# Plain fetches and early weight splits at the start of grouped attention, and padding zeros only behind each expert's rows

**Profile.** One profiled execution on the slowest core, in us unless ns is written; L12 is line 12 of the kernel. 1 busy time (PEld: TensorE's weight loads), 2 busy tenths in 40 slices (PEclk: granted clock), 3 DMA queues, 4 the chain that ended last, 5 costly groups with the idle time before them and its releaser, 6 DMA issues. The chain is left out here.

```text
span 2572.6 us, 55234 instructions
## 1 busy us (share of the span) xinstructions
PE 2137.4 (83%) x14820; PEld 1843.1 (72%) x14820; DVE 1704.4 (66%) x4711; ACT 1150.7 (45%) x3713; POOL 1050.5 (41%) x1237
## 2 busy tenths in 40 slices
PE   5488888729999999179888888998888889379988
PEld 4366676618777788068878787887878888379977
DVE  5377777724666544177877787777778778476656
ACT  3011111004444444066656566666666666343322
POOL 3166666651111111466545445555555510230054
PEclk9677667759999999589999999999999999789989
DMA  9777776256555555523222222222222200533364
GB/s 314 286 276 278 273 266 248 99 171 182 170 171 169 179 182 175 160 48 54 50 50 54 49 50 49 53 46 49 54 55 51 54 18 18 170 110 114 114 194 138
DMA packets 220187, 337.08 MB, mean 131 GB/s; under 512 B 25403, under 2 KB 154043, under 8 KB 218811
## 3 DMA queue, kind: packets, MB, share of 16 engines
q1 hardware_dynamic: 164083, 238.84, 28.3%
q0 software_dynamic: 53504, 92.32, 15.2%
q10 hardware_dynamic: 2304, 2.36, 0.3%
HBM read 139.69 MB, written 193.74 MB: 130 GB/s over the span
## 5 line engine op out<-in xcount | busy, mean ns | idle before, releaser
L1814 ACT ACTIVATE ga_probs<-bank,ga_bias 128x128 f32<-128x128 f32 (+1 forms) x512 | 214.9, 434 | 240.9 <-DVE ga_bias L1953 240.7
L316 POOL DMA_INDIRECT first_rows_by_expert<-rf_rows,rf_idx x256 | 249.8, 976 | 81.3 <-issue 77.7
L453 PE MATMUL bank<-gu,fe_xT 128*128 x1152 | 263.0, 351 | 7.9 <-issue 7.4
L1583 POOL DMA_INDIRECT ga_even_sum<-first_results_by_expert,ga_places_now x128 | 224.3, 1752 | 63.7 <-issue 36.3
L453 PEld LDWEIGHTS bank<-gu,fe_xT 128*128 128x128 f32 x1152 | 181.2, 190 | 86.8 <-issue 86.6
L1676 PE MATMUL bank<-ga_kr,ga_q 128*128 128x128 f32 (+1 forms) x1024 | 212.2, 331 | 17.3 <-issue 12.2
L436 POOL COPY fe_weight<-fe_xb 128x1 f32 x288 | 54.6, 190 | 407.0 <-DMA fe_xb<-first_rows_by_expert 378.2
L531 DVE SCALAR_TENSOR_TENSOR fe_gated<-fe_silu,fe_weight,bank 128x96 f32<-128x96 f32 x288 | 90.5, 314 | 179.4 <-ACT fe_silu L505 125.3
L1822 ACT ACTIVATE ga_probs<-ga_probs,ga_rinv 128x128 f32<-128x128 f32 (+1 forms) x512 | 207.8, 467 | 0.0
L1583 POOL DMA_INDIRECT ga_odd_sum<-first_results_by_expert,ga_places_now x128 | 191.9, 1499 | 39.0 <-issue 36.9
L1360 POOL DMA_INDIRECT rows_by_expert<-ro_rows,ro_idx x64 | 64.6, 1009 | 321.9 <-DVE ro_idx L1336 307.2
(11 more groups left out here) (360 smaller groups left out, 6892.4 us busy)
## 6 DMA issues: line engine op xcount, KB each, us to landing
rows_by_expert<-zeros SPq DMA_DIRECT2D x8, 9472.0 KB, 35.9
fe_xb<-first_rows_by_expert SPq DMA_DIRECT2D x288, 144.0 KB, 2.1
first_results_by_expert<-fe_y SPq DMA_DIRECT2D x144, 256.0 KB, 2.4
ex_xb<-rows_by_expert SPq DMA_DIRECT2D x80, 128.0 KB, 2.0
results_by_expert<-ex_y SPq DMA_DIRECT2D x80, 128.0 KB, 1.7
gu<-in_gu SPq DMA_DIRECT2D x1, 6144.0 KB, 21.9
gu<-in_gu SPq DMA_DIRECT2D x4, 1408.0 KB, 11.0
la_xin<-in_x SPq DMA_DIRECT2D x16, 256.0 KB, 9.0
```

The source lines that it names most:

```text
L316: self.nc.gpsimd.indirect_dma_start(out=by_expert[:, :], out_offset=bass.IndirectOffsetOnAxis(ap=self.idx[:, b, k, s:s + 1], axis=0), in_= ...
L453: last = nc.tensor.matmul(gu_banks[b % 2][:, 0:GU0], xT[:, b % TURNED, k, :], w["gu"][:, bass.ds(e, 1), k, :], start=(k == 0), stop=(k == ...
L1583: nc.gpsimd.indirect_dma_start(out=sums[half][:, k], out_offset=None, in_=results_by_expert[:, :], in_offset=bass.IndirectOffsetOnAxis(ap= ...
L1814: last = nc.scalar.activation(probs[:, r, c], s[:, c], ACT.Exp, bias=bias[:, r, tile:tile + 1], accum_out=rsum[:, r, tile:tile + 1])
```

**Old kernel.**

- median of three runs: 2572.8 us
- profiled execution, its own time: 2574.29 us
- its span: 2572.6 us
- TensorE, VectorE, ScalarE, GpSimd busy: 83%, 66%, 45%, 41% of the span
- TensorE busy in the first three of 40 slices (64 us each): 5, 4, 8 tenths
- mean granted clock of TensorE, 0 to 600 us: 0.72 of full speed
- clears of `rows_by_expert`: 8 stores of 9472.0 KB
- last matmul of the first layer's experts, start of grouped attention: about 1036 us, 1038.65 us
- low splits on VectorE in grouped attention: wk, wq, wv, wo: 1.23, 4.43, 1.22, 4.42 us
- high splits on ScalarE: wk, wq, wv, wo: 1.04, 3.62, 1.04, 3.60 us
- one accumulating fetch on GpSimd: 1.53 us and 0.30 us of issue
- one rope of two heads on VectorE (three groups of instructions): 0.68, 1.41, 0.69 us
- last stage of experts: x stored, slots of the last tiles known, table of blocks ready: 2212.20, 2230.72, 2241.98 us

**Task.**

```python
def _L0_attn_ref(x, ...):              # linear attention, 16 heads of 16, decay by slopes, in blocks of 64
    scores = einsum('bhid,bhjd->bhij', qb, kb) * intra_decay
    o = scores @ vb + (qb * q_decay) @ S
    return concat(o) @ Wout + bout

def _L0_ffn_ref(x, ...):               # 32 experts, up to 8 of them for a token
    probs = softmax(x @ gate_weight.T)
    top_vals, top_idx = top_k(probs, 8)          # kept until their sum passes 0.8, then normalised
    for w_gu, w_d, ce in experts:
        g, u = split(x @ w_gu.T); acc += (silu(g) * u) @ w_d.T * ce

def _L1_attn_ref(x, ...):              # grouped attention, 16 query heads, 4 key heads of 128, rope, causal
    h = rmsnorm(x) * ln_weight
    q, k, v = rope(h @ q_project.T + q_bias), rope(h @ k_project.T + k_bias), h @ v_project.T + v_bias
    return softmax(q @ k.T * scale + mask) @ v @ o_project.T

def _L1_ffn_ref(x, ...):               # 16 experts, 2 for a token, and a shared one
    topk_w, topk_idx = top_k(softmax(x @ gate_w.T), 2)
    y = einsum('eti,eih,te->th', swiglu(x @ w_gate_up), w_down, combine)
    return y + swiglu(x @ shared_gate_up) @ shared_down

x = x + _L0_attn_ref(layernorm(x)); x = x + _L0_ffn_ref(layernorm(x))
x = x + _L1_attn_ref(layernorm(x)); x = x + _L1_ffn_ref(layernorm(x))
```

**Modification.** Grouped attention, step 0: the eight result rows of a token are fetched by plain indirect DMAs (no accumulation) into eight places in the tiles of q, kr and v, which are not in use yet, without waiting for x; VectorE adds them to x. The other steps accumulate as before. The high parts of all four weights are taken by ScalarE ahead of everything else, and the low parts of the first three by VectorE between its adds. The eight clears of `rows_by_expert` are gone: one tile is zeroed at its end in the first stage, and in the last layer SyncE stores a tile of zeros behind each of the 16 experts' rows, behind the loads of the weights in its queue, and waits for them before it loads the first block.

```diff
-REGION = NT * P
+REGION = NT * P + P
-ROWS = E1 * REGION + BLOCKS * P
-ZEROS = 2 * C
+ROWS = E1 * REGION + P

 # linear attention, SyncE
             next_weights(sp)
             load_behind(0, 2, 0)
-            clear(sp, 0)
-            clear(sp, 1)
             with sp.Fori(0, (STEPS - 4) // 2) as i:
                 for u in range(2):
                     load_behind(2 * i + u + 1, 2 * i + u + 3, 1 - u)
                     store(2 * i + u, u)
-                clear(sp, i + 2)
...
-                def clear(sp, step):
-                    sp.dma_start(parts[bass.ds(step * each, each)].rearrange("n p r -> p n r"),
-                                 zeros[:].unsqueeze(1).to_broadcast([P, each, ZEROS])).then_inc(zeroed, 16)
                 def loads(sp):
...
+                    sp.dma_start(sorted_x[E1 * REGION:ROWS], zeros[:, 0:C]).then_inc(rows_begun, 16)

 # grouped attention
+        first_parts = [*(q[:, i].rearrange("p r t -> p (r t)") for i in range(4)),
+                       *(kr[:, i:i + 2].rearrange("p r t -> p (r t)") for i in (0, 2)), *(v[:, j] for j in range(T))]
 # GpSimd
             def find(step):
...
-                pool.wait_ge(loaded, 16 * (step + 1))
+                if not isinstance(step, int) or step > 0:
+                    pool.wait_ge(loaded, 16 * (step + 1))
+            def gather_first():
+                for s in range(K0):
+                    for k in range(T):
+                        pool.sem_inc(apart, 1)
+                        nc.gpsimd.indirect_dma_start(
+                            out=first_parts[s][:, k * C:(k + 1) * C], out_offset=None, in_=results_by_expert[:, :],
+                            in_offset=bass.IndirectOffsetOnAxis(ap=places_now[:, k, s:s + 1], axis=0)).then_inc(fetched[s], 16)
-            for n in range(2):
-                find(n)
-                gather(n, range(K0 // 2))
-                join(n, n)
-                if n == 0:
-                    pool.wait_ge(weights_loaded, weights_value)
-                inverse_deviation(n)
+            find(0)
+            gather_first()
+            pool.wait_ge(weights_loaded, weights_value)
+            inverse_deviation(0)
+            find(1)
+            gather(1, range(K0 // 2))
+            join(1, 1)
+            inverse_deviation(1)
 # ScalarE
+            for i in range(len(high)):
+                take_high(i)
             act.wait_ge(weights_loaded, weights_value)
             copy_hT(None, 0)
-            take_high(0)
-            take_high(1)
             copy_raw(None, 1, 0, w["bk"], 0)
             copy_raw(None, 2, 1, w["bk"], 1)
             copy_raw(None, 3, 2, w["bq"], 0)
-            take_high(2)
             copy_raw(None, 4, 3, w["bq"], 1)
-            take_high(3)
 # VectorE
+            dve.wait_ge(loaded, 16)
+            for s in range(K0):
+                dve.wait_ge(fetched[s], 16 * T)
+                if s > 0:
+                    dve.wait_ge(summed, s)
+                so_far = (sums[0] if s == 0 else xin[:, 0])[:].rearrange("p j c -> p (j c)")
+                nc.vector.tensor_tensor(xin[:, 0].rearrange("p j c -> p (j c)"), so_far, first_parts[s],
+                                        ALU.add).then_inc(summed if s < K0 - 1 else joined, 1)
+                if s % 2 and s // 2 < 3:
+                    take_low(s // 2)
             dve.wait_ge(weights_loaded, weights_value)
             statistics(0, 0)
             normalise(0, 0)
             low_hT(0, proj_banks[0])
-            take_low(0)
-            take_low(1)
...
-            take_low(2)

 # experts of the last layer, SyncE
         load_rest(sp)
+        sp.wait_ge(zeros_set, 1)
+        sp.wait_ge(ends_ready, 1)
+        for e in range(E1):
+            row = sp.value_load(end_rows[0:1, e:e + 1], min_val=0, max_val=E1 * REGION - P)
+            sp.dma_start(sorted_x[bass.ds(row, P), :], zeros[:]).then_inc(padded, 16)
+        sp.wait_ge(padded, 16 * E1)
         sp.wait_ge(table_ready, 1)
         sp.wait_ge(routing.scattered, 16 * K1 * NT)
 # VectorE, make_table
             dve.wait_ge(routing.ranks_read, LAST + 2)
+            nc.vector.tensor_scalar(end_rows[:], routing.next_slot[:], -1.0, None, ALU.add).then_inc(ends_ready, 1)
...
+            chain.add(nc.vector.tensor_scalar(table[:, :, 0], begin[:], float(E1 * REGION), None, ALU.min))
```

More of the change, by code:

```diff
@@ L318, in scatter, with first_experts @@
                 in_=self.rows[:, b, k], in_offset=None).then_inc(self.scattered[b], 16)
-def first_experts(nc, ctx, banks, w, weights_loaded, down_loaded, zeroed, routing, rows_by_expert, results_by_expert,
+def first_experts(nc, ctx, banks, w, weights_loaded, down_loaded, routing, rows_by_expert, results_by_expert,
                   results_at, zeros, used, used_later):
@@ L390, in pad @@
             row = queue.value_load(end_rows[0:1, e:e + 1], min_val=0, max_val=E0 * REGION0 - P)
-            queue.dma_start(rows_by_expert[bass.ds(row, P), :], zeros[:, 0:WIDTH]).then_inc(padded[odd], 16)
+            queue.dma_start(rows_by_expert[bass.ds(row, P), :], zeros[:]).then_inc(padded[odd], 16)
     @block.sync
@@ L423, in _ @@
             sp.wait_ge(y_stored[r], 16 * len(range(r, BLOCKS0 // 2, PAIRS)))
-        sp.wait_ge(zeroed, 16 * (NT // 4))
     @block.gpsimd
@@ L624, in lightning_phase @@
 def lightning_phase(nc, banks, w, weights_loaded, weights_value, next_weights, src, dst, used, routing, xout, rows_by_expert,
-                    rows_begun, clear):
+                    rows_begun):
     T = 2
@@ L788, in _ @@
             add_bias(0, 1)
-            pool.wait_ge(rows_begun, 32)
+            pool.wait_ge(rows_begun, 16 * 3)
             for t in range(PEELED):
@@ L1429, in grouped_phase @@
         wk, wq, wv, wo = zip(high, low)
+        first_parts = [*(q[:, i].rearrange("p r t -> p (r t)") for i in range(4)),
+                       *(kr[:, i:i + 2].rearrange("p r t -> p (r t)") for i in (0, 2)), *(v[:, j] for j in range(T))]
+        assert len(first_parts) == K0 and HKV * HD == T * C == 2 * TOK
         proj_banks, score_banks, pt_banks, attn_banks = banks[0:2], banks[2:4], banks[4:6], banks[6:8]
@@ L1435, in grouped_phase @@
         gathered = [[sem(f"gathered_{half}_{k}") for k in range(T)] for half in range(2)]
+        fetched = [sem(f"first_fetched_{s}") for s in range(K0)]
+        summed = sem("first_summed")
         joined = sem("joined")
@@ L1578, in gather @@
                             if r > 0:
-                                pool.wait_ge(gathered[half][k], 16 * (K0 // 2 * step + r))
+                                pool.wait_ge(gathered[half][k], 16 * (K0 // 2 * (step - 1) + r))
                             pool.sem_inc(apart, 1)
@@ L1590, in join @@
                     for k in range(T):
-                        pool.wait_ge(gathered[half][k], 16 * K0 // 2 * (step + 1))
+                        pool.wait_ge(gathered[half][k], 16 * K0 // 2 * step)
                 if before is not None:
@@ L2086, in run_experts @@
     moved = sb("moved", [P, NT * K1])
+    end_rows = sb("end_rows", [P, E1], I32)
+    zeros = sb("zeros", [P, C])
     xb = sb("xb", [P, RING, C])
@@ L2099, in run_experts @@
     table_ready = sem("table_ready")
+    zeros_set = sem("zeros_set")
+    ends_ready = sem("ends_ready")
+    padded = sem("padded")
     gu_high_ready = sem("gu_high_ready")
@@ L2332, in make_table @@
             chain.wait()
-            chain.add(nc.vector.scalar_tensor_tensor(table[:, :, 0], expert[:], float(REGION), begin[:], ALU.mult, ALU.add))
+            chain.add(nc.vector.scalar_tensor_tensor(begin[:], expert[:], float(REGION), begin[:], ALU.mult, ALU.add))
+            chain.wait()
+            chain.add(nc.vector.tensor_scalar(table[:, :, 0], begin[:], float(E1 * REGION), None, ALU.min))
             chain.add(nc.vector.tensor_scalar(table[:, :, 1], expert[:], float(E1 - 1), None, ALU.min))
@@ L2356, in low_down @@
             nc.vector.tensor_tensor(down[1][0:D, e], w["down"][0:D, e], down[0][0:D, e], ALU.subtract).then_inc(down_split, 1)
+        nc.vector.memset(zeros[:], 0.0).then_inc(zeros_set, 1)
         routing.statistics(dve, LAST, xout)
@@ L2628, in program @@
         loads_d = ctx.enter_context(nc.semaphore("weights_d"))
-        zeroed = ctx.enter_context(nc.semaphore("rows_zeroed"))
         rows_begun = ctx.enter_context(nc.semaphore("rows_begun"))
@@ L2635, in program @@
         with ExitStack() as early:
-            zeros = early.enter_context(nc.sbuf_tensor("zeros", [P, ZEROS], F32))
+            zeros = early.enter_context(nc.sbuf_tensor("zeros", [P, FirstRouting.WIDTH], F32))
             tables = {"router0": [P, KT, E0], "first_slot0": [P, E0], "tile_sizes0": [P, NT], "numbers0": [P, COLS0],
@@ L2668, in _ @@
                         pool.wait_ge(zeros_set, 1)
-                parts = sorted_x.rearrange("(n p r) c -> n p (r c)", p=P, r=ZEROS // C)
-                each = parts.shape[0] // (NT // 4)
-                def clear(sp, step):
```

(9 more changed lines are left out.)

**Estimate beforehand.** TensorE, busy 83% of the span, was taken to bound the long middles of all stages, with the change acting where every engine waits. Sum: 2573 - 28 - 17 + 7 = about 2535 us, range 2519 to 2553 us.

**Effect.** Run time went down by 1.7%.

The changed kernel takes 2531.0 us (median of 4 runs, 2527.1 to 2534.9) against 2574.6 us before (4 runs, 2569.9 to 2577.2): a ratio of 0.983, 95% interval 0.981 to 0.986, about 43 us. One of the four runs of late splits was slow (3503 us at a granted clock of 0.55, where the others have 0.90 to 0.91) and is left out of its median.

A forecast was written before the change was run, and what follows sets the result against it.

The forecast's parts named there:

- 28 us off: Start of the first stage: without the first two clears ahead of step 3's x load, VectorE's wait goes, 28 us off.
- the six later clears: First stage: the clears after the first two end no wait when removed, so nothing was counted for them.
- the freed load: First stage: the x load without clears ahead leaves near 61 us and lands about when VectorE asks, at 69 us.
- Plain fetches: Start of grouped attention: sixteen fetches leave by about 1060 us, sums join near 1071 instead of 1081.46 us, 11 us off.
- Early splits: Grouped attention, from sums to first scores: four ropes, two copies of v and wo's split, about 24 us instead of 30.
- The stores of zeros in the last layer: Last layer: sixteen stores behind the expert weights land perhaps at 2260 us, ScalarE wants rows near 2256 us; 7 us added.
- The slower case: Early steps bound by TensorE's low clock return 5 us, fetches give nothing, pads cost 20 us: about 2588 us; slower 0.03.

The follow-up runs named there:

- late splits: The changed kernel with the high and low splits of the four weights put back behind the first rows, plain fetches kept: 2537.7 us, ratio 0.986.

**Why the prediction was right.**

**The main cause.** The kernel took 43 us less chiefly because one 256 KB load of x no longer stands behind two clears of 9.5 MB in SyncE's queue: some 28 to 30 us. The new start of grouped attention gave 11 to 13 us more, and the stores of zeros took back 3. Before, the first two clears held the queue for 23 us, the load for step 3 began to be issued only at 64.6 us and took 23.57 us for it, and VectorE stood idle for 29.3 us until it landed. TensorE stood with it: it was busy for 40.5 of the first 100 us, 66.8 in the changed kernel. There the idle time is gone, and linear attention ends 29.6 us earlier. A kernel that still wrote all 75 MB of zeros, but had the first two clears behind that load, took 2544.5 us against 2572.7, 28 us less. In it and in the changed kernel the stage ends at 508.3 and 511.4 us, though 282 and 99 GB/s move between 100 and 500 us. The forecast of 28 us off was right, and so was counting nothing for the six later clears within that stage. The landing times show the order. The clears left at 41.0 and 41.5 us, and the later of the two landings came 56.2 us behind its issue, at about 97.5 us (the tile `zeros`, from 40 to 50 us, in the kernel before):

```profile
L2674 SPq DMA_DIRECT2D rows_by_expert<-zeros x2: 435/11534/22632, 41.0 to 41.5; - x2
DMA to landing us min/median/max: 31.3/43.8/56.2
```

The load of x, issued from 64.6 us on, landed 33.7 us later, at 98.3 us, about 1 us behind the later of the two clears. The Trainium skill says of the queue (DMA: Bandwidth & Descriptors, Queues, rings and completion order): on each DMA engine descriptors are consumed in the order of their ring. The trace agrees in that the load landed only behind both clears. No run sent the load through another queue, so whether it would have passed the clears there is not shown.

**When the freed load leaves.** The prediction had it out near 61 us. It left at 40 us with the load of step 2, so the condition of its wait was met by then. This changed nothing, since VectorE asks at about 70 us and found it there.

**Plain fetches.** Forecast 11 us off the time at which the sums of step 0 are ready, measured 9.4 us (44.1 to 34.7 us from the stage's start). The size was near, the reason only in part: the prediction let the adds and the low splits between them set the time. With the splits moved away from between the adds the sums were no earlier (the last add began 34.6 us into the stage, 34.0 with the splits there); VectorE waits for the last fetches, which share the DMA with some 5 MB of weights. GpSimd's issue ran as forecast (0.95 us and 0.30 us each) but for two: the last one took 5.05 us from 1028.14 us on, beside VectorE's split of wq (1027.95 us, 4.42 us), and an earlier one 1.91 us, beside the split of wk. Before, accumulating fetches took 5.71 and 4.63 us beside the splits of wq and wo; with the early splits put back, no plain fetch took over 1.25 us. A fetch issued while a split runs thus seems to last as long as the split; one that began together with the split of wq (1029.13 and 1029.12 us, in the kernel with no stores of zeros) took only 0.95 us. No run tested this by itself, and it cost the sums nothing here. The plain fetches were never run without the rest either: the whole new start was worth 10.9 and 12.6 us of time and the splits 6.7 of them, which leaves 4 to 6 us, less than the 9.4 us in the stage. Why is open; the intervals are some microseconds wide.

**Early splits.** Forecast 6 us, measured 6.4 us between the two traces and 6.7 us when they alone were put back (2537.7 against 2531.0 us). What is left, 24.5 us where about 24 were forecast, is the chain that was named: four ropes, two copies of v and the split of wo. TensorE stands idle for 8.45 us before the first scores, until VectorE has finished that split.

**The stores of zeros in the last layer.** Forecast 7 us lost, measured 4.1 us between the two traces, and 3.1 us against a kernel with no such stores. The forecast had the stores landed at about 2260 us and the first rows wanted by ScalarE at 2256 us. Both were too early, and the errors partly offset. The stores delay the first load of rows by 11.6 us (10.5 against the kernel without them), where the forecast's 2260 us would be about 7: they are issued one by one over 28.8 us, the longest issue taking 11 us, while the weights are still loading. But the limit they must pass is later than ScalarE's: in the kernel before VectorE is in its low splits of the down weights until 2264.4 us before it takes the low part of the first rows, so about 7 us of the delay are hidden. That the whole time came out right does not rest on this term.

**What was not forecast.** Between the first scores and the last store of x the changed kernel needs 3.1 us more than the kernel before, 1097.1 against 1094.0 us. A kernel with grouped attention as before and only the clears moved had 1096.9 us, so this is no cost of the new start. All five other profiles lie between 1096.8 and 1098.4 us; that the 1094.0 was a low execution is likely, but rests on one profile. The first layer's experts take about 2 us less in both kernels without clears; whether the missing clears are the cause stays open. In all, 38 us off were forecast and 43.6 measured: linear attention, the first layer's experts and the cheaper stores came out better than forecast.

**The slower case** (the early steps bound by TensorE's clock, fetches that give nothing, stores that cost 20 us, 2588 us) did not come true. The stores were issued one by one, as it feared, but cost 3 to 4 us; the fetches did wait for the DMA, and still gained. The granted clock from 100 to 500 us is 0.71 before and 0.72 after, and the idle time came back in full.

**What to carry to other kernels.**

In this kernel large transfers that nothing waits for did harm by their place in a queue more than by their bytes: look for a small load issued right behind them, and find the one whose reader has no slack. Sum a change stage by stage between marks, and for each added wait ask which engine would have been late anyway: a delay of the first rows by 10.5 to 11.6 us cost only 3 to 4 us. Work put into a stretch where an engine waits for memory was nearly free here (the sums were 0.6 us earlier, not later, with it), and a run with only that work put back showed it.

**What the runs showed of the hardware that was not expected.**

- Linear attention ran no slower with 282 GB/s of traffic than with 99 GB/s: TensorE was busy 325.3 and 327.4 us of the 400 us from 100 to 500 us, and the stage ended at 508.3 and 511.4 us.
- A plain indirect fetch occupied GpSimd for 0.95 us and an accumulating one for about 1.55 us, for the same 128 KB; beside a split of 4.4 us on VectorE single fetches took 4.6 to 5.7 us. The Trainium skill (DMA: Bandwidth & Descriptors, SWDGE vs HWDGE vs iDMA) has only GpSimd's DMAs accumulate; the price of it is this trace's.
- Linear attention's end scattered by some 4 us between executions of the same code: 541.0 and 545.0 us in the two kernels with the stall, 511.4 and 507.6 us in the two without clears. A difference of 3 us in one stage needs more than one pair of profiles.
